# A graph layer's messages leave PSUM on VectorE with their bias added, and ScalarE makes half of the weight matrices

### What does this kernel compute?

```python
def _layer(h, efeat, src, dst, W1, b1, W2, b2, W3, b3):
    m = (h[src] + efeat) @ W1 + b1
    score = jnp.sum(h[dst] * m, axis=-1)
    w = jnp.exp(score - segment_max(score, dst)[dst])
    denom = segment_sum(w, dst)
    neigh = segment_sum(w[:, None] * m, dst) / jnp.maximum(denom, 1e-30)[:, None]
    self_msg = jnp.where((deg == 0)[:, None], h @ W3 + b3, h @ W2 + b2)
    x = self_msg + neigh
    return jnp.where(x >= 0, x, x * NEG_SLOPE)
```

### Which lines change?

The messages' way out of PSUM moves from ACT (a copy) to DVE (an add of `shift`, the bias spread over all partitions); the bias product on PE goes, and with it the small steps that split the bias into three bfloat16 rows. `A` for the even edges stays on DVE; for the odd edges ACT makes |place - column| (`away`) and then relu(weight - weight x |place - column|), which is the weight where the place meets the column and zero elsewhere. Cut to its core:

```diff
 DVE
+                    V.scalar_tensor_tensor(nacol[:, b * GB:(b + 1) * GB], turned(0)[:, GB:2 * GB], -1.0, inv[:, 1, GB:2 * GB],
+                                           ALU.mult, ALU.mult).then_inc(s_acol, 1)
...
-                    for j in range(2):
-                        last = V.tensor_scalar(A[0:LANES, v % 4, j, :], iota_n[0:LANES, :], place[:, j, v:v + 1], acol[:, j, v:v + 1],
-                                               ALU.is_equal, ALU.mult)
-                    last.then_inc(s_A, 1)
+                    V.tensor_scalar(A[0:LANES, v % 4, 0, :], iota_n[0:LANES, :], place[:, 0, v:v + 1], acol[:, 0, v:v + 1],
+                                    ALU.is_equal, ALU.mult).then_inc(s_A, 1)
+
+                def messages_out(t):
+                    p, r, c = lanes(t), t.slot // GT % 2, t.slot % GT
+                    dve.wait_ge(s_M, t.count())
+                    if c == 0 and t.exists(2 * GT):
+                        dve.wait_ge(s_put[r], t.dma_count(1, slots=2 * GT))
+                    V.tensor_tensor(mt[0:p, r, c, :], pM[0:p, 0:P], shift[0:p, :], ALU.add).then_inc(s_evm, 1)
...
                 def body(n):
                     for step, after in ((normalise, STEP + 6), (running, STEP + 4)):
...
+                    t = tile_at(n, TILE - 1)
+                    if t.exists():
+                        messages_out(t)
                     for step, ahead in ((scores, -1), (finish, -SUM - 1), (spread, 1 - SUM)) + (() if l else ((encode, 4),)) + ((activate, -SUM - 1),):
...
-                    turns(dve, body, 4, SUM + 1)
+                    turns(dve, body, TILE, SUM + 1)
 ACT
-                    A_.copy(mt[0:p, r, c, :], pM[0:p, 0:P]).then_inc(s_evm, 1)
+                def distances(n):
+                    v = n.slot
+                    act.wait_ge(s_place, n.group_count(GB))
+                    if n.exists(2):
+                        act.wait_ge(s_A1, n.count(-1))
+                    A_.activation(away[:, v % 2, :], iota_n[0:LANES, :], ACT.Abs, scale=-1.0, bias=place[:, 1, v:v + 1]).then_inc(s_away, 1)
+
+                def spread_odd(n):
+                    v = n.slot
+                    act.wait_ge(s_away, n.count())
+                    if v % GB == 0:
+                        act.wait_ge(s_acol, n.group_count(GB) * 2)
+                    if n.exists(4):
+                        act.wait_ge(s_O, n.count(-3))
+                    A_.activation(A[0:LANES, v % 4, 1, :], away[:, v % 2, :], ACT.Relu, scale=nacol[:, v:v + 1],
+                                  bias=acol[:, 1, v:v + 1]).then_inc(s_A1, 1)
...
+                    if (n + (1 - SUM)).exists():
+                        spread_odd(n + (1 - SUM))
                     if (n - (SUM + 1)).exists():
                         own_out(n - (SUM + 1))
+                    if (n + (2 - SUM)).exists():
+                        distances(n + (2 - SUM))
...
-                    t = tile_at(n, TILE - 1)
-                    if t.exists():
-                        messages_out(t)
 PE
-                    T.matmul(pM[0:p, 0:P], consts["onesb"][:, 0:p], parts[:, :], start=True, stop=False, skip_group_check=True)
-                    T.matmul(pM[0:p, 0:P], gT[:, t.slot % 2, 0:p], w1[:, :], start=False, stop=True, skip_group_check=True).then_inc(s_M, 1)
+                    T.matmul(pM[0:p, 0:P], gT[:, t.slot % 2, 0:p], w1[:, :], start=True, stop=True).then_inc(s_M, 1)
...
                 def neighbours(n):
                     v = n.slot
                     pe.wait_ge(s_A, n.count())
+                    pe.wait_ge(s_A1, n.count())
```

More of the change, by code:

```diff
@@ L1099, in fast_layer @@
         w23 = sb("w23", [P, 2 * P], F32)
[L1100 to L1105, removed]
+        brow = sb("brow", [P, 3, P], F32)
+        shift = sb("shift", [P, P], F32)
         idx = sb("idx", [P, GSLOTS, GT], I32)
@@ L1129, in fast_layer @@
         A = sb("A", [LANES + 1, 4, 2, P], F32)
+        away = sb("away", [LANES, 2, P], F32)
+        nacol = sb("nacol", [LANES, RING], F32)
         u = sb("u", [P, 2, P], F32)
@@ L1144, in fast_layer @@
         (s_added, s_gT, s_evg, s_M, s_evm, s_T, s_evT, s_E, s_has, s_X, s_sc, s_ST, s_evS, s_up, s_peak, s_max, s_exp, s_run,
-         s_tot, s_AT, s_inv, s_acol, s_place, s_A, s_O, s_own, s_pre, s_out) = (
+         s_tot, s_AT, s_inv, s_away, s_A1, s_acol, s_place, s_A, s_O, s_own, s_pre, s_out) = (
             sem(n) for n in ("added", "gT", "evg", "M", "evm", "T", "evT", "E", "has", "X", "sc", "ST", "evS", "up", "peak", "max",
-                             "exp", "run", "tot", "AT", "inv", "acol", "place", "A", "O", "own", "pre", "out"))
+                             "exp", "run", "tot", "AT", "inv", "away", "A1", "acol", "place", "A", "O", "own", "pre", "out"))
         def turns(eng, body, ahead, behind):
@@ L1271, in _ @@
                     for n, b in enumerate((b1, b2, b3)):
-                        sp.dma_start(brow[:, n, :], b.rearrange("(o n) -> o n", o=1).to_broadcast([3, P])).then_inc(s_wload, 16)
+                        sp.dma_start(brow[:, n, :], b.rearrange("(o n) -> o n", o=1).to_broadcast([P, P])).then_inc(s_wload, 16)
                     sp.dma_start(m[LANES:LANES + 1, :, 0:P], b3.rearrange("(o r n) -> o r n", o=1, r=1).to_broadcast([1, RING, P])).then_inc(s_wload, 16)
@@ L1379, in normalise @@
                     dve.wait_ge(s_AT, first.group_count(GB))
+                    if first.exists(RING):
+                        dve.wait_ge(s_A1, first.count(GB - RING))
                     V.tensor_scalar(inv[:, 0, :], turned(1), 1e-30, None, ALU.max).then_inc(s_inv, 1)
@@ L1390, in spread @@
                     if v % GB == 0:
-                        dve.wait_ge(s_acol, n.group_count(GB))
+                        dve.wait_ge(s_acol, n.group_count(GB) * 2)
                         dve.wait_ge(s_place, n.group_count(GB))
-                    for j in range(2):
-                        last = V.tensor_scalar(A[0:LANES, v % 4, j, :], iota_n[0:LANES, :], place[:, j, v:v + 1], acol[:, j, v:v + 1],
-                                               ALU.is_equal, ALU.mult)
-                    last.then_inc(s_A, 1)
+                    V.tensor_scalar(A[0:LANES, v % 4, 0, :], iota_n[0:LANES, :], place[:, 0, v:v + 1], acol[:, 0, v:v + 1],
[6 more added lines that the diff above has]
+                    V.tensor_tensor(mt[0:p, r, c, :], pM[0:p, 0:P], shift[0:p, :], ALU.add).then_inc(s_evm, 1)
                 def finish(n):
@@ L1431, in _ @@
                     link(V.memset(sc[:, :, :], 0.0))
-                    link(V.memset(parts[:, :], 0.0))
                     dve.wait_ge(s_wload, 7 * 16)
@@ L1435, in _ @@
                     link(V.memset(A[LANES:LANES + 1, :, :, :], 1.0))
[L1436 to L1446, removed]
-                    turns(dve, body, 4, SUM + 1)
+                    link(V.tensor_tensor(shift[:, :], brow[:, 0, :], brow[:, 1, :], ALU.add))
+                    V.tensor_tensor(shift[:, :], shift[:, :], brow[:, 2, :], ALU.subtract).then_inc(s_prep, 1)
+                    dve.wait_ge(s_prep, 1)
+                    turns(dve, body, TILE, SUM + 1)
             @block.scalar
@@ L1504, in places @@
                         act.wait_ge(s_A, first.count(GB - RING))
+                        act.wait_ge(s_away, first.count(GB - RING))
                     A_.copy(place[:, :, b * GB:(b + 1) * GB], loc[:, :, bass.ds(first.number, GB)]).then_inc(s_place, 1)
@@ L1589, in scores_T @@
                     if first.exists(GB):
-                        pe.wait_ge(s_acol, first.group_count(GB, 0))
+                        pe.wait_ge(s_acol, first.group_count(GB, 0) * 2)
                     for j in range(2):
```

### What does the profiler show before the change?

One profiled execution on the slowest core, in us unless ns is written; L12 is line 12 of the kernel. 1 busy time (PEld: TensorE's weight loads), 2 busy tenths in 40 slices (PEclk: granted clock), 3 DMA queues, 4 the chain that ended last, 5 costly groups with the idle time before them and its releaser, 6 DMA issues. The chain is left out here.

```text
span 3233.9 us, 73716 instructions
## 1 busy us (share of the span) xinstructions
PE 2282.0 (71%) x16370; PEld 1911.0 (59%) x16370; DVE 2665.3 (82%) x13178; ACT 1274.3 (39%) x5090; POOL 2091.8 (65%) x2385
## 2 busy tenths in 40 slices
PE   2699999999976999999998635455550555555552
PEld 1488888888864888888887512222220555554542
DVE  6399999999983988998997769999991587877877
ACT  0344444444423444444454203333330244454545
POOL 1888777777408888887883017777775777766600
PEclk9999999999997999999999855555555787686875
DMA  1688877878636888887886234444422778787763
GB/s 37 181 237 235 234 232 232 235 226 239 193 106 181 234 235 230 245 240 224 238 242 176 75 116 160 160 152 147 149 97 67 200 197 234 203 225 214 198 172 111
DMA packets 601935, 607.14 MB, mean 188 GB/s; under 512 B 115570, under 2 KB 544804, under 8 KB 595354
## 3 DMA queue, kind: packets, MB, share of 16 engines
q1 hardware_dynamic: 548826, 523.48, 54.2%
q0 software_dynamic: 52672, 78.97, 9.7%
HBM read 419.48 MB, written 182.65 MB: 186 GB/s over the span
## 5 line engine op out<-in xcount | busy, mean ns | idle before, releaser
L1967 PE MATMUL r_p<-r_xg,r_A 128*128 128x128 f32 x2352 | 394.6, 338 | 362.1 <-DVE r_A L1839 362.1
L1967 PEld LDWEIGHTS r_p<-r_xg,r_A 128*128 128x128 f32 x2352 | 363.8, 245 | 393.1 <-DVE r_A L1839 393.0
L1284 POOL DMA_INDIRECT q_hs<-h,q_idx x392 | 426.7, 1089 | 201.4 <-DMA q_idx<-in_src_dram 135.6
L1796 POOL DMA_INDIRECT r_xa<-xtab,r_idx x392 | 435.8, 1112 | 181.6 <-issue 120.3
L1560 PE MATMUL q_pX<-q_hb,q_onehot 128*96 128x128 f32 x3128 | 483.6, 277 | 78.3 <-DVE q_prod L1343 75.9
L598 POOL DMA_INDIRECT src_sorted<-src_recs,p_pos x392 | 400.5, 1022 | 202.6 <-issue 105.5
L1394 DVE TENSOR_SCALAR q_A<-iota_n,q_place,q_acol 96x128 f32<-96x128 f32 x1564 | 522.5, 384 | 0.0
L1284 POOL DMA_INDIRECT q_hs<-in_x_dram,q_idx x392 | 408.2, 1041 | 161.8 <-DMA q_idx<-in_src_dram 96.7
L1581 PE MATMUL q_pO<-q_m,q_A 97*128 97x128 f32 (+1 forms) x3128 | 481.4, 276 | 0.0
L1467 ACT COPY q_mt<-q_pM 128x128 f32<-128x128 f32 (+1 forms) x784 | 207.8, 265 | 687.4 <-PE q_pM L1548 682.4
L1575 PE MATMUL q_pO<-q_w,q_hT 128*128 128x256 f32 x1564 | 473.1, 384 | 2.5 <-DVE q_pre L1401 1.3
(11 more groups left out here) (273 smaller groups left out, 4771.3 us busy)
## 6 DMA issues: line engine op xcount, KB each, us to landing
q_m<-g SPq DMA_DIRECT2D x782, 96.0 KB
h<-q_o SPq DMA_DIRECT2D x194, 256.0 KB
q_eg<-in_edge_attr_dram SPq DMA_DIRECT2D x96, 512.0 KB, 4.0
g<-q_mt SPq DMA_DIRECT2D x96, 512.0 KB
r_xg<-xs SPq DMA_DIRECT2D x196, 198.0 KB
q_rows<-rows SPq DMA_DIRECT2D x196, 192.0 KB
xtab<-p_a SPq DMA_DIRECT2D x12, 2112.0 KB
xs<-r_xa SPq DMA_DIRECT2D x48, 528.0 KB
```

What stands on the lines that cost most here:

```text
L1284: pool.indirect_dma_start(out=hs[0:p, r, c, :], out_offset=None, in_=hin, in_offset=bass.IndirectOffsetOnAxis(ap=idx[0:p, r, c:c + 1], axi ...
L1796: pool.indirect_dma_start(out=xa[0:p, r, c, :], out_offset=None, in_=xtab, in_offset=bass.IndirectOffsetOnAxis(ap=idx[0:p, r, c:c + 1], ax ...
L1967: last = nc.tensor.matmul(pR[k][:, h * P:(h + 1) * P], A[:, k, j, h * P:(h + 1) * P], xg[:, k, j, 0:P], start=(j == 0), stop=(j == SJ - 1))
```

### How long did it take before?

| | |
|---|---|
| time, median of 3 | 3220.87 us |
| the profiled execution: its own time, its span | 3235.66 us, 3233.9 us |
| busy: PE, DVE, ACT, POOL | 71%, 82%, 39%, 65% of the span |
| 400 to 800 us (layer 0): PE, DVE, ACT, POOL busy | 381.34, 387.79, 191.48, 291.85 us of 400 |
| 1200 to 1600 us (layer 1): the same | 382.26, 362.71, 195.44, 332.99 us of 400 |
| share of DMA in these two stretches | 0.80, 0.82 |
| granted TensorE clock in both | 1.00 of full speed |

### What was expected?

The prediction took a loop between DVE and PE, 2.19 us, as each round's floor. With another 0.1 us, 2.04 becomes about 2.31: 0.27 x 782 rounds = 210 us more, so 3430 us, range 3270 to 3510.

### What happened to the run time?

Run time went up by 5.0%.

3383.88 us, the median of 4 runs (3381.93 to 3384.28), beside 3221.85 us for the kernel before (now of 4 runs too): ratio 1.0499, 95% interval 1.048 to 1.0518. The change costs 162 us. The profiled execution took 3381.93 us, its span is 3380.2 us.

What follows compares the result with a forecast made beforehand.

Steps and rivals of the forecast that it cites:

- The loop's length: DVE's add and scores, then PE's own rows up to the messages' arrival: 0.21 + 0.64 + 1.34 = 2.19 us, no round shorter.
- What does not fit into the slack: DVE's scans, encoding and normalising, once in 4 or 16 rounds: estimated to add another 0.1 us a round.
- The sum: Whole kernel: a round goes from 2.04 to about 2.31 us, 0.27 x 782 rounds = 210 us more.
- ACT's two instructions "fit beside its load": On ACT, two small instructions come and one copy goes; claimed to fit beside its load.
- A gain of 0.05 to 0.15 us a round by busy time alone: What a round would lose from changed work on DVE and PE, counting busy time alone: 0.05 to 0.15 us.
- 3160 us if the loop did not bind: Strongest opposite case: loop overlaps more, PE and DVE stay limits, each round gains 0.08 us: 3160 us; chance of faster 0.12.

Runs made afterwards that it cites:

- run 21: Not a follow-up run: the words come from "messages run 21 rounds ahead", where "run" is a verb; no measured time belongs to it.

### Why was the prediction right, and where its steps missed?

The main cause of the 162 us is a loop through DVE and PE that the change closes once per round. On DVE the add of the messages stands ahead of the scores; it waits for PE's product of the same round, and PE's own rows of the next round wait for the scores. With only these two steps of DVE swapped, the kernel took 3243 us instead of 3384, beside 3222 to 3230 before the change. With DVE's build of A moved in between them, it took 3544 (a single run). A wait on ACT is the smaller cause: mended alone it gave back 30 us (1.2% by the ratios to before), and on top of the swap another 0.4%.

- **The loop's length: right.** The prediction added it up from the trace of before as 0.21 (add to scores) + 0.64 (scores to PE's next own rows) + 1.34 (own rows to the next add) = 2.19 us; the trace after shows 2.20 from add to add in most rounds of two stretches of 400 us, and none there under 2.16. Each term came from start to start, semaphores included, and not from durations. Rounds of before in which PE did not wait were 1.87 us apart.
- **What does not fit into the slack: about the right size, in part by luck.** The prediction put 0.1 us a round for DVE's scans, encoding and normalising, which come in every fourth or sixteenth round. 174 and 178 rounds in 400 us (2.30 and 2.25 us) leave 0.10 and 0.05 above the loop. But part of that is the wait on ACT, which the prediction put at nothing: with that wait moved out of the way there were 177 and 180 rounds (2.26 and 2.22 us), which leaves 0.06 and 0.02 for everything else.
- **The sum: too large by 48 us.** The prediction took 0.27 us x 782 rounds = 210 us; the measured times differ by 162. Its own terms, 2.19 and 0.1, make 2.29; it went on with 2.31, which is 16 us too many. The rest lies in both factors. A round went from 2.08 to 2.30 us in the first layer (192 and 174 rounds in 400 us) and from 2.04 to 2.25 in the second, so it grew by 0.22 and 0.21. And the loop binds only where a round has both an add and scores: messages run 21 rounds ahead, so the last 21 blocks of a layer have no add beside them, which leaves 370 rounds a layer. The trace bears this out: those last 21 rounds took 1.70 us each after the change, for 1.89 and 1.99 before, so without the loop the rounds became shorter. 0.22 x 740 = 163 us; that it meets the 162 so closely is partly luck, as the two profiled executions, from which the 0.22 comes, differ by 146 us.
- **ACT's two instructions "fit beside its load": missed.** By busy time they fit (242 of 400 us), but ACT works in order, and the one that needs the softmax weights stood at the head of its round. Once in 16 rounds it waited, 2.4 us on average in the first layer's stretch and 1.9 in the second's, with the copies that PE needs behind it. Moved to the end of the round on its own, the time fell by 30 us. Put into the kernel before on its own, this half of the change cost 18 us; how much of that is the wait and how much the added work no run separates. The Trainium skill states the same of these engines: page "Perfetto Trace Analysis", section "Tensor Engine Instruction (MATMUL, LD_WEIGHTS)", has ACT, DVE and GPSIMD as strict FIFO (first in, first out). The trace agrees: 11 waits of up to 2.5 us in a stretch with 174 rounds, and the copy of the transposed edges behind each.
- **A gain of 0.05 to 0.15 us a round by busy time alone, and 3160 us if the loop did not bind: missed.** With the order mended on both engines the kernel took 3224 us, 0.9996 of before (0.9983 to 1.0008). The busy time did go down: 2610 us on DVE for 2665 over the whole execution, and 2210 on PE for 2282, which is 0.07 and 0.09 us a round. The time did not follow. The Trainium skill, page "Perfetto Trace Analysis", section "Identifying the Most-Contended Engine", says to improve the engine with the highest occupancy first. Here DVE, the busiest before (82% of the span), got a little less work by the change (2624 us), and the time rose by 5%; mended, it got less still, and the time came out even. What the next limit is stays open. In the mended kernel DVE is still busy for 383 of 400 us in the first layer. POOL's gathers and DMA show the same share as before (DMA 0.81 and 0.83 beside 0.80 and 0.82). Either fits a limit there, but no run tested it.

### What carries over to other kernels?

When a step moves to another engine, read where in that engine's order it lands: what it waits for, what stands behind it, and who waits for that. If the way leads back to what it waits for within one round, add the links up from start to start; the sum is a floor for the round, however idle the engines are. A step that waits on another engine belongs behind the steps that others wait for, and a wait that comes only once in many rounds counts too.

### What did the runs show of the hardware?

An activation with bias and scale both from columns took 0.49 us on 96x128, one with a bias column alone 0.39, a plain copy out of PSUM of 128x128 0.25 to 0.27, so the odd matrix costs ACT 0.88 us a round for the 0.33 us that DVE takes for its build when undisturbed. With the build of A moved ahead of the scores, DVE let the scores, which do not need it, start 0.26 us after a build that the trace shows as 0.33 us long; an add of 0.29 us let them start after 0.21. So what an instruction adds to a chain of its engine is read from start to start.
